# Convolution of k and v on half blocks of positions, with the shifted copy of the grids made on chip

## The diff under test

The 16 positions of a block are taken as two halves of 8 positions, 64 partitions each. For k and v a tile of weights holds one half in partitions 0 to 63 and the same half, one block further on, in partitions 64 to 127. The window of the upper or the lower half of the outputs then doesn't reach into all halves: of the four accumulation steps two have 128 moving columns, and two have 64. The grids of k and v are loaded into 64 partitions, one buffer in place of two, and VectorE copies them to the other 64, one element on. The order of ScalarE's high parts goes from v, q, k to v, k, q. The q convolution stays; its grid tile, the stores of grids and kernels, and the layout of `qconv` (1,024-byte pieces on reading in the third stage, 4,096-byte pieces on writing) follow the new layout.

```diff
+HALF = POS // 2 * D
...
                 def store_grid(b, T):
                     wait_grid(sp, b, T * NCH + NCH - 2)
...
-                    place = (T % 2) * 2 + T // 2 if T < 4 else T
-                    sp.dma_start(dview(K.grids, place * (128 * POS * NB * GRID) + b * GRID,
-                                       (POS * NB * GRID, 128), (NB * GRID, POS), (1, GRID)),
-                                 view(G[T % 3], 0, (GRID, POS), (1, GRID))).then_inc(g_stored[T % 3].sem, 16)
+                    if T >= 4:
+                        sp.dma_start(dview(K.grids, T * (128 * POS * NB * GRID) + b * GRID,
+                                           (POS * NB * GRID, 128), (NB * GRID, POS), (1, GRID)),
+                                     view(G[T % 3], 0, (GRID, POS), (1, GRID))).then_inc(g_stored[T % 3].sem, 16)
+                        return
+                    for low in range(2):
+                        sp.dma_start(dview(K.grids, ((T % 2 * 2 + low) * HEADS + T // 2 * 16) * (HALF * NB * GRID) + b * GRID,
+                                           (POS // 2 * NB * GRID, 128), (NB * GRID, POS // 2), (1, GRID)),
+                                     view(G[T % 3], low * (POS // 2) * GRID, (GRID, POS // 2), (1, GRID)))\
+                            .then_inc(g_stored[T % 3].sem, 16)
...
+    HALVES = ((1, 0, 2, 0, 128), (0, 1, 0, 0, 128), (0, 0, 4, 0, 64), (1, 1, 0, 64, 64))
...
-        P = [{k: sb(f"P{k}{i}", [128, NB, GRID], f32) for k in KIND} for i in range(2)]
-        W5 = [{k: sb(f"W5{k}{i}", [128, 2 * TW], f16) for k in KIND} for i in range(2)]
+        P = {k: sb(f"P{k}", [128, 2, NB * GRID], f32) for k in KIND}
+        W5 = [{k: sb(f"W5{k}{i}", [128, 2 * TW if k == "q" else TW], f16) for k in KIND} for i in range(2)]
...
-        p_in = [{k: signal(f"p_in_{k}{i}", 1, 16) for k in KIND} for i in range(2)]
-        w_in = [{k: signal(f"w_in_{k}{i}", BLK, 16) for k in KIND} for i in range(2)]
-        q_stored = [signal(f"q_stored{i}", NB, 16) for i in range(2)]
+        p_in = {k: signal(f"p_in_{k}", 1, 16) for k in "kv"}
+        shifted = {k: signal(f"shifted_{k}", 2) for k in "kv"}
+        q_in = [signal(f"q_in{i}", 1, 16) for i in range(2)]
+        PIECES = {"k": 2, "v": 2, "q": BLK}
+        w_in = [{k: signal(f"w_in_{k}{i}", PIECES[k], 16) for k in KIND} for i in range(2)]
+        q_stored = [signal(f"q_stored{i}", 2, 16) for i in range(2)]
...
         def grid_rows(kind, odd, i):
-            half, dx = i // 2, i % 2
-            return view(P[odd][kind], half * 4 * GRID + dx, (GRID, 4), (GW, GW), (1, BLOCKS))
+
+            half, which = i // 2, i % 2
+            at = odd * NB * GRID + which if kind == "q" else which * NB * GRID
+            return view(P[kind], at + half * 4 * GRID, (GRID, 4), (GW, GW), (1, BLOCKS))
...
                 def load_kernels(odd, h, kind, again=True):
                     if again:
                         sp.wait_ge(full[kind].sem, full[kind].at(h - 2, PAIRS - 1))
-                    for a in range(BLK):
-                        sp.dma_start(W5[odd][kind][a * 32:(a + 1) * 32, :],
-                                     dview(K.kern5, (KIND[kind] * HEADS + h) * (32 * 2 * EROW) + (BLK - 1 - a) * 4 * D,
-                                           (2 * EROW, 32), (EHALF, 4), (1, TW // 2))).then_inc(w_in[odd][kind].sem, 16)
-
-                def load_grids(odd, h, kind, again=True):
+                    if kind == "q":
+                        for a in range(BLK):
+                            sp.dma_start(W5[odd]["q"][a * 32:(a + 1) * 32, :],
+                                         dview(K.kern5, h * (32 * 2 * EROW) + (BLK - 1 - a) * 4 * D,
+                                               (2 * EROW, 32), (EHALF, 4), (1, TW // 2))).then_inc(w_in[odd]["q"].sem, 16)
+                        return
+                    for dx in range(2):
+                        sp.dma_start(W5[odd][kind][dx * HALF:(dx + 1) * HALF, :],
+                                     dview(K.kernh, ((KIND[kind] * 2 + dx) * HEADS + h) * (HALF * TW), (TW, HALF), (1, TW)))\
+                            .then_inc(w_in[odd][kind].sem, 16)
+
+                def load_q(odd, h, again=True):
                     if again:
-                        sp.wait_ge(split[kind].sem, split[kind].at(h - 2, 3))
-                    sp.dma_start(P[odd][kind][:], dview(K.grids, (KIND[kind] * HEADS + h) * (D * POS * NB * GRID),
-                                                        (NB * GRID, POS), (POS * NB * GRID, D), (1, NB * GRID)))\
-                        .then_inc(p_in[odd][kind].sem, 16)
-
-                def store(odd, h):
-                    for b in range(NB):
-                        if b % 2 == 0:
-                            sp.wait_ge(done["q"].sem, done["q"].at(h, b // 2))
-                        sp.dma_start(dview(K.qconv, h * (D * POS * 2 * NBLK) + b * (2 * 128 * POS * 2 * NBLK),
-                                           (2 * NBLK, POS), (POS * 2 * NBLK, D), (1, 2 * NBLK)),
-                                     view(Q16[odd], b * 2 * NBLK, (1, 2 * NBLK))).then_inc(q_stored[odd].sem, 16)
+                        sp.wait_ge(split["q"].sem, split["q"].at(h - 2, 3))
+                    sp.dma_start(P["q"][:, odd, :], dview(K.grids, (2 * HEADS + h) * (D * POS * NB * GRID),
+                                                          (NB * GRID, POS), (POS * NB * GRID, D), (1, NB * GRID)))\
+                        .then_inc(q_in[odd].sem, 16)
+
+                def load_halves(kind, h, again=True):
+
+                    if again:
+                        sp.wait_ge(split[kind].sem, split[kind].at(h - 1, 3))
+                    sp.dma_start(P[kind][0:HALF, :, :],
+                                 dview(K.grids, (KIND[kind] * 2 * HEADS + h) * (HALF * NB * GRID),
+                                       (NB * GRID, HALF), (HEADS * HALF * NB * GRID, 2), (1, NB * GRID)))\
+                        .then_inc(p_in[kind].sem, 16)
+
+                def store(odd, h, half):
+                    sp.wait_ge(done["q"].sem, done["q"].at(h, 2 * half + 1))
+                    sp.dma_start(dview(K.qconv, h * (D * POS * NB * 2 * NBLK) + half * (NB // 2 * 2 * NBLK),
+                                       (NB * 2 * NBLK, POS), (POS * NB * 2 * NBLK, D), (1, NB // 2 * 2 * NBLK)),
+                                 view(Q16[odd], half * (NB // 2 * 2 * NBLK), (1, NB // 2 * 2 * NBLK)))\
+                        .then_inc(q_stored[odd].sem, 16)
...
                 def body(sp, odd, h, following=True, further=True):
                     if following:
                         for kind in KIND:
                             load_kernels(1 - odd, h + 1, kind)
                     if further:
-                        for kind in KIND:
-                            load_grids(odd, h + 2, kind)
-                    store(odd, h)
+                        load_q(odd, h + 2)
+                    if further:
+                        load_halves("v", h + 2)
+                    store(odd, h, 0)
+                    if further:
+                        load_halves("k", h + 2)
+                    store(odd, h, 1)
...
-                def rows_high(kind, odd, use, former):
-                    act.wait_ge(p_in[odd][kind].sem, p_in[odd][kind].at(use, 0))
+                def rows_high(kind, odd, use, h, former):
+                    if kind == "q":
+                        act.wait_ge(q_in[odd].sem, q_in[odd].at(use, 0))
                     act.wait_ge(full[kind].sem, full[kind].at(former, PAIRS - 1))
                     for i in range(4):
+                        if kind != "q" and i < 2:
+                            act.wait_ge(shifted[kind].sem, shifted[kind].at(h, i))
                         act.activation(rows_of_blocks(kind, odd, i, 0), grid_rows(kind, odd, i), ACT.Copy)\
                             .then_inc(dense[kind].sem, 1)
...
-                            rows_high("vqk"[m], 1 - odd, hp + odd, h - 1)
+                            rows_high("vkq"[m], 1 - odd, hp + odd, h + 1, h - 1)
...
+                def shift(kind, h, low):
+
+                    dve.wait_ge(p_in[kind].sem, p_in[kind].at(h, 0))
+                    nc.vector.tensor_copy(P[kind][HALF:128, low, 0:NB * GRID - 1], P[kind][0:HALF, low, 1:NB * GRID])\
+                        .then_inc(shifted[kind].sem, 1)
+
...
                     for m in range(PAIRS):
                         low_k(m)
+                        if following and m < 2:
+                            shift("vk"[m], h + 1, 0)
                         low_v(m)
+                        if following and m < 2:
+                            shift("vk"[m], h + 1, 1)
                         low_q(m)
                         head_sums(m)
...
                     def conv_blocks(kind, m):
 
                         if m == 0:
-                            pe.wait_ge(w_in[odd][kind].sem, w_in[odd][kind].at(hp, BLK - 1))
```

(91 more changed lines are left out.)

3 lines of the change are left out of this document (2 added, 1 removed).

## The computation

```python
def _L0_conv_ref(x, w_qkv, w_dw, w_pw, w_proj):      # x: (8, 256, 64, 64), DIM = 8, HEADS = 32
    qkv = _conv2d(x, w_qkv)                          # 1x1, 256 -> 768
    agg = _conv2d(qkv, w_dw, groups=3 * td, pad=SCALE // 2)     # 5x5 depthwise
    agg = _conv2d(agg, w_pw, groups=3 * HEADS)                  # 8x8 per head and kind
    ms = jnp.concatenate([qkv, agg], axis=1)
    ms = ms.reshape(B, -1, 3 * DIM, H * W).transpose(0, 1, 3, 2)
    q, k, v = jnp.split(ms, 3, axis=-1)
    q, k = jax.nn.relu(q), jax.nn.relu(k)
    v = jnp.pad(v, ((0, 0), (0, 0), (0, 0), (0, 1)), constant_values=1.0)
    kv = jnp.einsum('bgnd,bgne->bgde', k, v)
    out = jnp.einsum('bgnd,bgde->bgne', q, kv)
    out = out[..., :-1] / (out[..., -1:] + EPS)
    return _conv2d(out.transpose(0, 1, 3, 2).reshape(B, -1, H, W), w_proj)

x = x + _L0_conv_ref(_gn(x), ...)
x = x + _L1_conv_ref(_gn(x), ...)                    # 3x3, 256 -> 256, inputs and result quantised
```

## The kernel as it stood

| | |
|---|---|
| time, median of 3 (lowest to highest) | 3232.05 us (3229.12 to 3234.58) |
| the profiled execution: its time, its span | 3240.34 us, 3238.5 us |
| busy, whole span | PE 3032.7 us (94%), DVE 1938.8 (60%), ACT 1397.0 (43%), POOL 1227.8 (38%) |
| 1725 to 2250 us, in the second stage (525 us) | PE 522.86, PEld 437.68, DVE 257.28, ACT 285.36, POOL 260.88 us; granted clock 1.00 |
| DMA in that stretch | share 0.67, 159 GB/s |

### One profiled run, no edit

One profiled execution on the slowest core, in us unless ns is written; L12 is line 12 of the kernel. 1 busy time (PEld: TensorE's weight loads), 2 busy tenths in 40 slices (PEclk: granted clock), 3 DMA queues, 4 the chain that ended last, 5 costly groups with the idle time before them and its releaser, 6 DMA issues. The chain is left out here.

```text
span 3238.5 us, 72707 instructions
## 1 busy us (share of the span) xinstructions
PE 3032.7 (94%) x28192; PEld 2068.9 (64%) x28192; DVE 1938.8 (60%) x3459; ACT 1397.0 (43%) x2097; POOL 1227.8 (38%) x850
## 2 busy tenths in 40 slices
PE   3999999989999996999999999999977999999999
PEld 1566665656556665888888888888853555555454
DVE  7665665757666553445445445445457788777773
ACT  2636454454636344555555555555412222222220
POOL 4133131404133115554454454454434443544430
PEclk9999999999999998999999999999978999999999
DMA  5574756666474548676676576676343433443331
GB/s 201 173 253 139 216 172 187 187 179 188 146 246 130 179 160 199 153 169 149 153 166 154 143 168 157 154 167 154 95 129 104 132 117 114 145 134 125 115 113 72
DMA packets 310029, 504.95 MB, mean 156 GB/s; under 512 B 20528, under 2 KB 203952, under 8 KB 297392
## 3 DMA queue, kind: packets, MB, share of 16 engines
q1 hardware_dynamic: 309680, 500.09, 54.4%
HBM read 277.06 MB, written 222.95 MB: 154 GB/s over the span
## 5 line engine op out<-in xcount | busy, mean ns | idle before, releaser
L1715 PE MATMUL bank<-o_XQ,o_w 128*128 128x512 f16 x2304 | 517.0, 383 | 4.0 <-POOL o_XQ L1352 4.0
L994 POOL TENSOR_TENSOR c_Xv<-c_Pv,c_Xv 128x1088 f16<-128x1088 f32 x128 | 275.7, 2187 | 540.6 <-ACT c_Xv L1012 540.6
L1715 PEld LDWEIGHTS bank<-o_XQ,o_w 128*128 128x128 f16 x2304 | 225.1, 98 | 273.2 <-issue 8.9
L116 PE MATMUL bank<-c_W5k,c_Xk 128*128 128x128 f16 x2048 | 353.5, 220 | 22.4 <-DVE c_Xk L1049 18.1
L116 PE MATMUL bank<-c_W5v,c_Xv 128*128 128x128 f16 x2048 | 351.1, 219 | 3.3 <-issue 3.3
L117 PE MATMUL bank<-c_W5k,c_Xk 128*128 128x128 f16 x2048 | 353.4, 220 | 0.0
L118 PE MATMUL bank<-c_W5k,c_Xk 128*128 128x128 f16 x2048 | 353.4, 220 | 0.0
L117 PE MATMUL bank<-c_W5v,c_Xv 128*128 128x128 f16 x2048 | 351.1, 219 | 0.0
L118 PE MATMUL bank<-c_W5v,c_Xv 128*128 128x128 f16 x2048 | 351.1, 219 | 0.0
L116 PE MATMUL bank<-d_XH,d_wqh 128*128 128x512 f16 x768 | 294.4, 383 | 31.9 <-DVE d_XL L523 12.0
L117 PE MATMUL bank<-d_XH,d_wql 128*128 128x512 f16 x768 | 294.1, 383 | 0.0
(11 more groups left out here) (180 smaller groups left out, 8119.1 us busy)
## 6 DMA issues: line engine op xcount, KB each, us to landing
grids<-d_G SPq DMA_DIRECT2D x48, 2312.0 KB, 11.4
c_Pk<-grids SPq DMA_DIRECT2D x32, 1156.0 KB, 8.1
c_Pv<-grids SPq DMA_DIRECT2D x32, 1156.0 KB, 13.4
c_Pq<-grids SPq DMA_DIRECT2D x32, 1156.0 KB, 17.5
d_X<-xp SPq DMA_DIRECT2D x32, 1024.0 KB, 13.5
d_XR<-xp SPq DMA_DIRECT2D x64, 512.0 KB, 4.2
x1a<-d_XR SPq DMA_DIRECT2D x64, 512.0 KB, 5.9
qconv<-c_Q SPq DMA_DIRECT2D x256, 128.0 KB, 6.5
```

What stands on the lines that cost most here:

```text
L116: nc.tensor.matmul(out, wh, mh, start=start, stop=False)
L994: pool.tensor_tensor(rows_of_blocks(kind, odd, i, 1), grid_rows(kind, odd, i), rows_of_blocks(kind, odd, i, 0), ALU.subtract).then_inc(spl ...
L1715: ins = nc.tensor.matmul(ps(("c", i))[:], w1[:, tap * 2 + kt, mt * 128:(mt + 1) * 128], view(XQ[par], kt * PADW * PADW + (8 * n + tap // 3 ...
```

## Expected

The prediction took TensorE to set the pace in the convolution stage, about 1,100 us for 32 heads. Sum: 3232 - 169 (narrow matmuls) + 48 (copies, late k load) + 3 (longer start) = 3114 us, range 3065 to 3175.

## Measured

Slower: a run takes 1.3% more time than it did.

The changed kernel takes 3274.2 us (median of 4, 3269.0 to 3281.28) against 3230.86 us before: ratio 1.0134, 95% interval 1.011 to 1.0158, so 43 us slower. The forecast was 3114 us.

The account below looks back on a forecast made before the run.

Parts of the forecast that it names:

- its path through a pair: Convolution stage: ScalarE's copies and evictions plus 0.7 us on VectorE, against 7.3 us until TensorE needs them; no slack.
- A matmul of 64 columns should take half of 0.055 us.: Convolution stage, TensorE: interval between matmuls falls from 0.055 us at 128 moving columns to about 0.028 us at 64.
- That saves 5.3 us per head, 169 us in all.: Convolution stage: 192 of 384 k and v matmuls per head narrow, saving 5.3 of some 34.5 us; not all arrives.
- Four copies per head, 1.3 to 2.7 us each, one of them on the path of the second pair.: VectorE's copies of 2311 elements; the one ahead of the second pair's v subtraction costs 1.3 to 2.7 us per head.
- the forecast took off 48 us, for the copies and the late load: Convolution stage: 1.5 us per head of the narrow matmuls' saving lost, 48 us in all.
- The k load comes late and costs 1 us more per head.: Single-buffered k grids load in 8.1 us, starting some 3 us into a head; copy wanted about 10 us in.
- The way to a slower kernel that was named: Late k load blocks VectorE's queue and v eviction, ScalarE's copies pile up: 6 us per head, 3255 us; slower 0.05.
- A subtraction of k takes 1.28 us, and its place in time is no matter.: VectorE's 1088-element subtraction, 1.28 us in the profile, gave the copies' rate; the sum has no term for the new order.
- 3 us for a longer start.: Allowance of 3 us, once, added to the forecast time for a longer start.
- The smaller reads of the last stage cost little.: Last stage: smaller reads cost little, since its matmuls set the pace; no term in the sum.

## Afterwards

### Why the prediction was wrong

The main cause: the change also reordered ScalarE's high parts from v, q, k to v, k, q. GpSimd's subtractions of q then fall at the same time as VectorE's subtractions of k, both with all operands in SBUF, and hold each other up: k's go from 1284 to about 2300 ns, q's from 2190 to about 2700 ns. VectorE's instructions on the evicted k and v come behind them, and TensorE waits for these about 2.2 us in the fourth pair of nearly every head. With the old order put back alone the changed kernel took 3194.6 us in place of 3274.2, 80 us less and 1.3% faster than the kernel before. With GpSimd's subtractions of q cut to two elements, and the new order kept, k's took 1284 ns again and the kernel 3187.6 us. In the old kernel the new order alone cost 35 us, less than in the changed one, whose pairs are shorter.

The step of the prediction that failed is its path through a pair: ScalarE's copies and evictions, with 0.7 us on VectorE at the end, against the 7.3 us that TensorE takes. It left out VectorE's subtractions of k ahead of that last instruction in the fourth pair, and put the new order at nothing, without a reason. ScalarE was in time there (its high parts of k and v were done at 1791.8 us, and TensorE was ready for the sum at 1793.5), while two subtractions of k, 5.84 us in place of 2.5, kept it on the evicted k and v until 1795.6. The new order was worth 80 of the 160 us between forecast and result; 63 more are the narrow matmuls, which gave 106 us in place of 169.

Point by point:

- *A matmul of 64 columns should take half of 0.055 us.* Right: 0.028 us. The Trainium skill, page "TensorE: Matmul & The Clock Gate", section "Back-to-back issue gap", gives about 25 ns, for a matmul by itself, as the floor up to 64 columns; the trace has 25 ns at 16 columns and 28 at 64, so it agrees closely.
- *That saves 5.3 us per head, 169 us in all.* Mis-sized. The 48 matmuls of k or v for one pair of images fell by 0.61 us; eight such runs per head are 4.9 us, and the best heads of the old kernel with the narrow matmuls alone are 4.4 us shorter. All of that kernel was 106 us faster. Two losses were seen in it. In gaps of TensorE in the middle of runs, which the trace of the kernel before doesn't have, some 26 us went, and their cause is open. And even with the old order k's subtractions met q's in some heads of the shorter pairs, which grew the gaps of the fourth pair by 9 us.
- *Four copies per head, 1.3 to 2.7 us each, one of them on the path of the second pair.* The size is about right, in part by luck: a copy takes 1.36 us undisturbed, and k's take 2.3 us because GpSimd is busy, which the prediction did not know. Cutting the four to two elements was worth 45 to 48 us; the forecast took off 48 us, for the copies and the late load. Even cut so, k's copies still took 1.33 us each beside GpSimd, and the second pair kept 38 of its 50 us of gaps.
- *The k load comes late and costs 1 us more per head.* No. It landed in 8.5 us, and k's copies waited for it 2.4 us in all, in 27 heads. The way to a slower kernel that was named, this load blocking VectorE, did not occur, though its 3255 us lay near the result.
- *A subtraction of k takes 1.28 us, and its place in time is no matter.* The duration was read from a trace in which GpSimd's and VectorE's subtractions never overlapped: GpSimd did v and q back to back and ended at 1630.4 us, VectorE began on k at 1631.1 us. The swap of two letters in the order ended that. It came to 80 us.
- *3 us for a longer start.* The stage began 14.5 us later in the trace; the first wait for k alone grew by 12 us. Before the first of k's subtractions VectorE now copies k and v, and the subtractions are held up by GpSimd there too. The size is rough: the stage began between 1229 and 1246 us in the three traces with the old layout, and between 1256 and 1261 us in the five with the new one.
- *The smaller reads of the last stage cost little.* Right: the third stage is 1 us longer.

The sum, from the runs: the narrow matmuls alone 3129 us, copies 46, order 80, and 19 us left, of which the later start can be most: 3274 us. The effects of the copies and of the order were seen to add up: the copies are worth 45 us with the new order and 48 us with the old.

The traces show how the two engines hold each other up: one waits until an instruction of the other has ended. With the copies cut to two elements, all 62 copies of k in the loop ended 0.02 to 0.04 us after one of GpSimd's subtractions. In the old kernel with the new order, each of the 93 lengthened subtractions of k ended 1.15 us after one of GpSimd's. What in the chip does that, no run shows. The Trainium skill, page "GPSIMD Engine Reference", section "Specifications", says that GpSimd's SBUF interfaces are shared with VectorE, with contention for Vector instructions that have two SBUF inputs or run in a mode that uses two ports. The traces agree: k's subtraction has two SBUF inputs and nearly doubles, the plain copy, which takes half the time per element (2311 in 1357 ns, against 1088 in 1284), goes to 2345 ns, and the subtraction of v with one input in PSUM stays at 685 to 692 ns beside a busy GpSimd.

### What to carry to other kernels

Before moving elementwise work in time, look at what GpSimd and VectorE do at the same moment. A duration from the profile holds only for the neighbours that the instruction had in that trace; for instructions on SBUF alone it nearly doubled here when the other engine was busy, while VectorE's with one input in PSUM stayed at 0.69 us. When a change carries a reordering with it, test the reordering by itself: here it cost 80 us where the whole loss was 43, and the change without it is a gain. When stages get shorter, ask anew which instructions meet: the narrow matmuls alone brought some of q's and k's subtractions together, with the order as it was.

### What the runs showed of the hardware

- A VectorE copy of 2 elements took 162 ns by itself and 1327 ns in the mean where GpSimd was busy on SBUF. So VectorE does not merely run at a lower rate there: the copy is held until GpSimd's instruction of 2.2 us is done, and ends 0.02 to 0.04 us later. It goes the other way too: GpSimd's subtraction of q, 2.19 us by itself, took up to 3.24 us beside VectorE's of k.
- A gap of some 2 us on TensorE was followed by about 4 us at a mean granted clock of 0.60, which cost 1.4 us more on a run of 2.0 us. Of the 31 changes from one head to the next, 14 were followed by a slowed run and 17 were not. Behind gaps of 1.3 us in each head, in the old kernel with the new order, 29 of 31 runs of k were not slowed.
- The same matmuls with fewer columns left 49 us of "issue" gaps in place of 12, some 26 us of them in the middle of runs. What holds TensorE there was not tried.
